# Where VectorE's loop over the sequences begins: routing places ahead of the attention's sums

**Profile.** One profiled execution on the slowest core, in us unless ns is written; L12 is line 12 of the kernel. 1 busy time (PEld: TensorE's weight loads), 2 busy tenths in 40 slices (PEclk: granted clock), 3 DMA queues, 4 the chain that ended last, 5 costly groups with the idle time before them and its releaser, 6 DMA issues. The chain is left out here.

```text
span 2122.8 us, 46671 instructions
## 1 busy us (share of the span) xinstructions
PE 1917.4 (90%) x15392; PEld 1651.9 (78%) x15392; DVE 1341.1 (63%) x4451; ACT 1161.0 (55%) x2670; POOL 752.0 (35%) x702
## 2 busy tenths in 40 slices
PE   3899489999999999999999999981999999999997
PEld 3897267777777777777777777761999999999997
DVE  4222458888888888798889888942444444444442
ACT  2553346666666666666666666720554545454542
POOL 4100011434334343434343434332243434343434
PEclk9999669999999999999999999995999999999999
DMA  9852300101001010101010101014778787878784
GB/s 247 166 120 59 74 9 17 34 28 32 29 28 33 28 32 28 33 28 31 22 39 21 36 25 36 26 37 124 177 172 198 172 196 175 193 176 191 180 189 89
DMA packets 211702, 187.47 MB, mean 88 GB/s; under 512 B 52532, under 2 KB 192792, under 8 KB 211544
## 3 DMA queue, kind: packets, MB, share of 16 engines
q1 hardware_dynamic: 179480, 157.11, 27.8%
q0 software_dynamic: 32112, 29.23, 9.4%
HBM read 140.31 MB, written 48.09 MB: 89 GB/s over the span
## 5 line engine op out<-in xcount | busy, mean ns | idle before, releaser
L1631 POOL DMA_INDIRECT out<-task_out,task_ids x159 | 266.7, 1677 | 390.1 <-DVE task_out L1564 333.9
L1673 PE MATMUL psum<-task_w,task_hidden 128*128 128x192 f32 x1908 | 318.9, 326 | 0.5 <-DVE task_out L1562 0.5
L1673 PEld LDWEIGHTS psum<-task_w,task_hidden 128*128 128x128 f32 x1908 | 308.9, 190 | 0.8 <-issue 0.8
L1340 PE MATMUL psum<-back_t,w 96*128 96x273 f32 x1024 | 250.2, 397 | 2.4 <-ACT back_t L1037 2.4
L1174 POOL DMA_INDIRECT dispatched<-rows,dest x192 | 210.0, 1094 | 106.6 <-issue 55.1
L1340 PEld LDWEIGHTS psum<-back_t,w 96*128 96x128 f32 x1024 | 195.3, 192 | 52.9 <-issue 5.0
L1600 ACT ACTIVATE task_hidden<-psum,task_b 128x384 f32<-128x384 f32 x318 | 183.1, 581 | 81.4 <-PE psum L1662 80.0
L1590 ACT ACTIVATE task_w_hi<-task_w 128x768 fp32r<-128x768 f32 x106 | 83.8, 838 | 253.8 <-DMA task_b<-expert_b 253.8
L1137 POOL TENSOR_TENSOR v_ext<-v,gate_tmp 91x576 f32<-91x576 f32 x32 | 37.4, 1168 | 451.8 <-DVE gate_tmp L710 451.8
L352 PE MATMUL psum<-w_class,pixels_t 128*128 128x192 f32 (+1 forms) x840 | 141.3, 334 | 11.8 <-DVE pixels_t L255 11.6
L1562 DVE TENSOR_TENSOR task_out<-psum,task_b 128x192 f32<-128x192 f32 x159 | 57.0, 358 | 147.0 <-PE psum L1673 147.0
(11 more groups left out here) (217 smaller groups left out, 4444.3 us busy)
## 6 DMA issues: line engine op xcount, KB each, us to landing
task_w<-in_ffn_w SPq DMA_DIRECT2D x53, 576.0 KB, 4.2
task_w<-in_ffn_w SPq DMA_DIRECT2D x53, 384.0 KB, 4.4
task_w<-in_ffn_w SPq DMA_DIRECT2D x106, 192.0 KB, 4.5
pixels<-in_x SPq DMA_DIRECT2D x28, 672.0 KB, 11.7
task_rows<-dispatched SPq DMA_DIRECT2D x53, 288.0 KB, 3.4
h<-tokens SPq DMA_DIRECT2D x34, 204.8 KB
h_again<-tokens SPq DMA_DIRECT2D x34, 204.8 KB
out<-h SPq DMA_DIRECT2D x32, 204.8 KB
```

The lines of the kernel that those rows point to most:

```text
L1340: last = MM(bank[FB[m] + j][:, 0:L], w12[:, kk, j, m * 128:(m + 1) * 128], xb[:, kk, :], start=(kk == 0), stop=(kk == 1))
L1631: nc.gpsimd.indirect_dma_start(out=out, out_offset=bass.IndirectOffsetOnAxis(ap=ids[:, u % 4, q:q + 1], axis=0), in_=ys[:, p, q, :], in_of ...
L1673: last = MM(DOWN[q % 2][:, 0:D], hid[:, p, m, q * 128:(q + 1) * 128], w2[:, p, m, :], start=(m == 0), stop=(m == NM - 1))
```

**Timings so far.**

- time, median of 3 (lowest, highest): 2126.29 us (2124.93, 2130.47)
- profiled execution: its own time, its span: 2124.89 us, 2122.8 us
- TensorE matmul (PE) busy: 1917.4 us, 90%
- TensorE weight load (PEld) busy: 1651.9 us, 78%
- VectorE (DVE) busy: 1341.1 us, 63%
- ScalarE (ACT) busy: 1161.0 us, 55%
- GpSimd (POOL) busy: 752.0 us, 35%

**Task.**

```python
h = tok(x); h = concatenate([h, txt], axis=1)
h = h + attn(layernorm(h))      # cumulative sums over the tokens, 12 heads, then a gated FFN
flat = layernorm(h)
logits = flat @ router_w.T      # 8 experts
top_w, top_i = top_k(softmax(logits), 2)
for e in range(8):
    out += w_e * (gelu(flat @ w1[e] + b1[e]) @ w2[e] + b2[e])
h = h + out
```

**Modification.** The block `o.places(); t.logits_in(); o.destinations(); t.top()` leaves the end of VectorE's `period_begin` and becomes the beginning of its `period_end`. As the objects of a period are made anew in `period_end`, its Tail begins its count of chained steps at two, those of the norm done in `period_begin`. No operation and no wait is added or dropped, and no other engine's program is touched.

```diff
             class Tail:
...
-                def __init__(self, t):
-                    self.n, self.lane, self.k, self.wait = t.n, t.lane, 0, waiter(dve, t.n)
+                NORM = 2
+
+                def __init__(self, t, k=0):
+                    self.n, self.lane, self.k, self.wait = t.n, t.lane, k, waiter(dve, t.n)
...
             def period_begin(f_, a_, b_, t_, o_):
-                a, b, t, o = a_ and Attention(a_), b_ and Back(b_), t_ and Tail(t_), o_ and Tail(o_)
+                a, b, t = a_ and Attention(a_), b_ and Back(b_), t_ and Tail(t_)
...
                 if a:
                     a.scores(2, 0, 2)
+
+            def period_end(f_, a_, b_, t_, o_):
+                f, a = f_ and Front(f_), a_ and Attention(a_)
+                b, t, o = b_ and Back(b_), t_ and Tail(t_, Tail.NORM), o_ and Tail(o_)
                 if o:
                     o.places()
                 if t:
                     t.logits_in()
                 if o:
                     o.destinations()
                 if t:
                     t.top()
-
-            def period_end(f_, a_, b_, t_, o_):
-                f, a = f_ and Front(f_), a_ and Attention(a_)
-                b = b_ and Back(b_)
                 if a:
                     a.sums(0, 2, 0)
                     a.sums(2, 1, 6).then_inc(att_done, 1)
```

**Estimate beforehand.** The prediction put VectorE's jump, idling it 2.97 us before the sums TensorE waits for, on the path. L1248 starting 1.5 us earlier, 13 times, saves 19.5 us with nothing added or removed: 2107 us, range 2099 to 2114.

**Outcome.** Faster: a run takes 1.6% less time than it did.

The kernel now takes 2090.89 us (2089.93 to 2091.91, 4 runs), against 2125.61 us (2124.80 to 2130.47, 4 runs) for the kernel before on the same chip. The ratio is 0.984, 95% interval 0.983 to 0.985: 34.7 us less, 2.67 us for each of the 13 passes of the loop.

What follows compares the result with a forecast made beforehand.

Steps and rivals of the forecast that it cites:

- only the jump moves: VectorE's loop: work order stays; the back edge moves from before the attention's sums, idling 2.97 us, to between last scores and places.
- the jump starts when the scores end: VectorE's new seam: scores end at 812.36, the jump takes 2.97 us, so places begin at about 815.35, 1.25 us late.
- the forecast slip: TensorE's transposes, which overwrite the logits' banks, start 0.7 to 0.8 us later because VectorE reads the logits 0.9 to 1.0 late.
- 1.5 us a jump: TensorE's L1248, waiting for the attention's sums, starts at 821.65, 1.5 us earlier; 13 times 1.5 us is 19.5 us.
- The way to the other side: Jump falls ahead of a more urgent release: 0.7 us slip only added, old stall stays, about 2135 us; slower had chance 0.02.

**Why the prediction was right in direction and short in size.**

**The main cause.** The change moves the loop's backward jump on VectorE, which takes its sequencer 2.8 us, to a place where all of it is covered: it is issued before the last two scores products begin (865.8 against 866.13 us), and ends (868.6) before TensorE's ranks release VectorE (869.15). At the old place, ahead of the attention's sums, nothing lay queued and nothing was waited for, so VectorE stood idle for 2.97 us and TensorE for 2.28 us behind it. Two periods of the loop shrink from 72.0 to 69.2 us, and with 13 passes the kernel takes 34.7 us less, 2.67 us a jump. That the cover does it was shown directly: with one wait added that holds the sequencer back until the scores have ended, and the jump at its new place, an idle time of 2.98 us came back and about 9 us of the gain were lost. No more was lost because 1.7 us of that idle time would have gone into the wait for the ranks anyway.

**Right: only the jump moves.** The order of VectorE's operations is the same, the jump was costing about 2.97 us before the sums, and it was on the path of TensorE's products that wait for the sums. The row "issue" before the sums, 35.2 us in 12 times, is gone.

**Wrong, the step that failed: that the jump starts when the scores end.** The prediction put the whole 2.97 us behind the last scores product, and so had places begin 1.25 us late and TensorE's transposes slip by 0.7 to 0.8 us. That adds a time of the sequencer to a time of the engine. The sequencer issues long operations and goes on: it reached the jump about 0.3 us before the first of the two products began to run. Of the 2.8 us some 0.3 us ran beneath the operation ahead (865.8 to 866.13), 1.35 us beneath the scores, and the rest, 1.1 us, in the 1.68 us wait for TensorE, of which it left 0.5 us. The slip was nil. At the old place the same reading happened to be right, since the jump followed an operation of 0.18 us that itself came after a wait for its predecessor. Where the sequencer is made to wait for the scores, the forecast slip appears as forecast: TensorE waits 0.78 us for the logits. Two readings on the way were a little off and changed nothing: the forecast took the overlap of the two products off a row that already held it (the scores end at 812.44 us, not 812.36), and logits read 0.95 us late are read from 816.11 us, not 816.25.

**Wrong in size: 1.5 us a jump.** Even in that run, with the forecast slip, two periods take 70.1 us, 1.9 us less than before, not 1.5. Summed over 12 passes from jump to jump, TensorE's wait for the sums, 27.0 us, is gone, and a wait for the logits of 10.4 us has come; the forecast had these two. It put two more at nothing: TensorE's idle time before its products with the attention's states (L1300 before) falls from 4.6 to 2.1 us, and the time in which it counts as busy from 817.2 to 813.4 us. That makes (27.0 - 10.4 + 2.5 + 3.8) / 12, or 1.9 us a pass. In the kernel after, the wait for the sums is gone, TensorE waits 4.2 us longer for VectorE's sum `h` (L793; 12.7 before, 16.9 now) and 1.6 us less before the products with the states, and is busy for 9.1 us less: 2.8 us a pass. So of the 16 us that the forecast fell short, the run with the added wait puts about 9 us on the slip that never came, and the two terms put at nothing, 0.5 us a jump, come to about 7 us. Why TensorE is busy for less time with the same products stays open: 0.15 us a pass is its pace between the transposes and the products behind them (5.20 us undisturbed, 5.35 us in the forecast), and the trace only models where its products end.

**The way to the other side** was the slip alone, with the old stall staying: about 2135 us. That did not come, as the old stall went with the jump. But that a jump costs more ahead of a more urgent release is real at other places: with the jump behind places, ahead of the reading of the logits, the kernel took 2148.6 us, and with the jump ahead of the last scores products 2184.4 us, where the kernel before took 2122.7 us. There the lower clock of TensorE came on top of the wait.

**What to carry to other kernels.**

A hardware loop's jump belongs to the engine's sequencer, so price it at each candidate place by what covers it: long operations already issued ahead of it without a wait on each other, and after it a wait for another engine that would be there anyway. Compare the branch's own time stamp with the start of the operations around it, not the end of the last operation with the idle time that follows. Moving a loop's seam by two instructions can cost more than it ever gained: against the kernel before, the jump behind the scores gained 35 us here, and the jump ahead of them lost 62 us.

**What the runs showed of the hardware.**

**The jump is dear on VectorE alone.** In the kernel before, in one pass, the jumps of ScalarE (ACTq) and GpSimd (POOLq) at the same line read:

```profile
L503 ACTq COMPARE_BRANCH  x1: 45/45/45, 872.8 to 872.8; - x1
L503 ACTq FUSED_REGOPS  x1: 50/50/50, 873.1 to 873.1; - x1
...
L503 POOLq COMPARE_BRANCH  x1: 45/45/45, 874.8 to 874.8; - x1
L503 POOLq FUSED_REGOPS  x1: 50/50/50, 875.0 to 875.0; - x1
```

That is 0.2 to 0.3 us against 2.8 to 2.9. TensorE's sequencer takes 0.3 us in the same pass (870.5 to 870.8). In the kernel after, one packet of 0.01 MB on the queue of instructions moves between 865 and 869 us, the stretch of the jump shown, and 64 packets, 0.52 MB, between 385 and 1300 us, about five to a pass of the loop. The Trainium skill, Runtime: NRT & Kernel Launch, Instruction fetch mechanics, says that a taken branch whose target lies outside the two pages of instructions held forces a fetch by DMA before execution goes on. The packet in the jump agrees with it. The kernel before shows the same: two such packets between 818 and 822 us, and 62 between 385 and 1300 us. Whose packets these are the trace doesn't tell, and no run made VectorE's loop short enough to stay within, so this cause of the 2.8 us is argued and not shown.

**A wait of TensorE of nearly the same length cost several times itself at another place.** In the kernel before TensorE idled about 2.3 us before its products in each pass, and the granted clock stayed at 1.00, the level of 2.4 GHz. With the jump behind places the idle time was 2.37 us, after a stretch of other short work, and the clock over the next 10 us read 0.88 and 0.78. With the jump ahead of the scores it was 2.50 us, and the clock read 0.53, 0.50 and 0.60, near the level of 1.2 GHz, over the next 15 us. The three places differ in what runs around them, so how much of it is the length of the wait alone stays open. But the passes from jump to jump can be compared with those of the kernel after. Behind places a pass takes 5.1 us more, of which 2.0 us are TensorE's idle time and 3.1 us are more busy time for the same products; ahead of the scores it takes 8.2 us more, 2.3 us idle and 5.9 us busy. The granted clock over these passes reads 0.96 and 0.92, so by an estimate (0.04 of 74.3 us is 3.0 us, 0.08 of 77.4 us is 6.2 us) the lower clock accounts for about all of the added busy time.
